# Output projection in two fp16 halves with two blocks interleaved, and VectorE's scan steps moved behind the mixing

**Trace summary.** One profiled execution on the slowest core, in us unless ns is written; L12 is line 12 of the kernel. 1 busy time (PEld: TensorE's weight loads), 2 busy tenths in 40 slices (PEclk: granted clock), 3 DMA queues, 4 the chain that ended last, 5 costly groups with the idle time before them and its releaser, 6 DMA issues.

```text
span 1420.6 us, 16076 instructions
## 1 busy us (share of the span) xinstructions
PE 1235.8 (87%) x5453; PEld 631.9 (44%) x5453; DVE 810.5 (57%) x1193; ACT 715.3 (50%) x977; POOL 427.6 (30%) x451
## 2 busy tenths in 40 slices
PE   2785657999999998999899999999999988987997
PEld 0342423445345454545345454545445534553442
DVE  6855765555564756656564756665564543564333
ACT  4253445455664376535564386536654455425334
POOL 0062713304602082204702083205511262105200
PEclk9876768999999999999999999999999998997998
DMA  7116342201832057201831056302831072201102
GB/s 266 55 53 224 119 158 60 60 30 42 283 90 71 1 168 226 59 30 61 278 84 59 0 191 203 88 1 92 273 75 45 14 261 77 75 30 60 30 1 88
DMA packets 83168, 144.81 MB, mean 102 GB/s; under 512 B 25504, under 2 KB 58288, under 8 KB 80944
## 3 DMA queue, kind: packets, MB, share of 16 engines
q1 hardware_dynamic: 69392, 109.46, 24.3%
q0 software_dynamic: 12288, 34.68, 7.5%
q10 hardware_dynamic: 1440, 0.05, 0.1%
HBM read 92.19 MB, written 51.98 MB: 101 GB/s over the span
## 4 chain that ended last, share of the span: by engine, by line
PE 42%; issue 17%; POOL 12%; DVE 11%; ACT 10%; DMA 7%; SPq 1%; ACTq 0%; DVEq 0%; POOLq 0%
PE c_ps L812 12%; POOL rows L1695 7%; PE c_ps L636 6%; PE c_ps L637 6%; PE c_ps L638 6%; DMA x<-in_x 4%; POOL yg L1636 2%; POOL gate_p L1693 2%; PE b_ps L783 2%; PE b_ps L784 2%; ACT decay L1004 1%; DMA rows<-rows_sb,idx_a 1%; DVE decay L1431 1%; DVE d_rhs L1470 1%; PE c_ps L801 1%
## 5 line engine op out<-in xcount | busy, mean ns | idle before, releaser
L812 PE MATMUL c_ps<-u_xs,out_w 128*128 128x512 f32 x512 | 229.6, 601 | 4.2 <-ACT gr L1044 3.7
L636 PE MATMUL c_ps<-xn,in_w 128*128 128x512 f16 x448 | 171.5, 383 | 12.7 <-ACT gr L1044 11.4
L637 PE MATMUL c_ps<-xn,in_w 128*128 128x512 f16 x448 | 171.1, 382 | 0.0
L638 PE MATMUL c_ps<-xn,in_w 128*128 128x512 f16 x448 | 170.8, 381 | 0.0
L1695 POOL DMA_INDIRECT rows<-rows_sb,idx_a x128 | 150.8, 1178 | 33.5 <-issue 28.8
L1636 POOL DMA_INDIRECT yg<-y_rows,idx_c x128 | 147.7, 1154 | 37.8 <-issue 36.9
L812 PEld LDWEIGHTS c_ps<-u_xs,out_w 128*128 128x128 f32 x512 | 97.2, 192 | 120.4 <-issue 105.4
L1063 ACT ACTIVATE gr<-c_ps,out_b 128x512 f32<-128x512 f32 x64 | 44.0, 687 | 202.1 <-PE c_ps L812 202.1
L636 PE MATMUL a_ps<-decay,in_w 128*128 128x512 f16 x256 | 105.0, 410 | 32.9 <-ACT u_xs L982 17.6
L1615 POOL TENSOR_TENSOR rs<-gv,cst 128x4 f32<-128x4 f32 (+1 forms) x11 | 15.0, 1363 | 371.4 <-DVE gv L1297 371.4
L1666 POOL TENSOR_TENSOR w_own<-w_end,cst 128x256 f32<-128x256 f32 x16 | 10.0, 622 | 349.5 <-DVE w_end L1444 349.5
(11 more groups left out here) (215 smaller groups left out, 2370.6 us busy)
## 6 DMA issues: line engine op xcount, KB each, us to landing
xp<-rows SPq DMA_DIRECT2D x16, 1092.0 KB, 7.4
xa<-in_x SPq DMA_DIRECT2D x8, 2048.0 KB, 9.7
y_rows<-xp SPq DMA_DIRECT2D x16, 1024.0 KB, 4.6
x<-in_x SPq DMA_DIRECT2D x28, 512.0 KB, 5.2
rows_sb<-c_rows SPq DMA_DIRECT2D x56, 256.0 KB, 4.6
out<-x SPq DMA_DIRECT2D x28, 512.0 KB, 3.0
xn<-in_in_w SPq DMA_DIRECT2D x1, 2048.0 KB, 7.8
rows<-rows_sb,idx_a POOLq DMA_INDIRECT x128
```

The source lines that it names most:

```text
L636: nc.tensor.matmul(out, w[:, 0, kt, cols], hi[kt], start=kt == 0, stop=False)
L637: nc.tensor.matmul(out, w[:, 0, kt, cols], lo[kt], start=False, stop=False)
L638: mm = nc.tensor.matmul(out, w[:, 1, kt, cols], hi[kt], start=False, stop=kt == KT - 1)
L812: mm = nc.tensor.matmul(c_ps[c_bank(c, use)][:, :], out_w[:, kt, m * P:(m + 1) * P], u[:, kt, :], start=kt == 0, stop=kt == KT - 1)
```

**Old kernel.**

| what | value |
|---|---|
| time, median of 3 runs | 1422.36 us (1421.32 to 1423.3) |
| the profiled execution | 1422.41 us, span 1420.6 us |
| PE busy | 1235.8 us (87%) |
| DVE busy | 810.5 us (57%) |
| ACT busy | 715.3 us (50%) |
| POOL busy | 427.6 us (30%) |
| mean granted TensorE clock | 0.932 |
| chain that ended last, by engine | PE 42%, issue 17%, POOL 12%, DVE 11%, ACT 10%, DMA 7% |

**Reference program.**

```python
xz = silu(in_proj_w @ gn(x) + in_proj_b)            # x_ssm, res, gate
xf = silu(depthwise_conv3(x_ssm))                   # per head: permuted tokens
dt, B_t, C_t = split(dbc_w @ xf + dbc_b)
y = selective_scan(xf, softplus(dt), A, B_t, C_t, D)  # then the inverse permutation
y = y * silu(gate) + res                            # u in the kernel
x = x + silu(out_proj_w @ y + out_proj_b)           # the projection that is changed
x = x + (last_w @ gn(x) + last_b)
```

**Change tried.** out_w is split like the other weights into a high and a low fp16 half with one scale. u is formed in f32 in `gt` and scaled; ScalarE writes its high half (high_u, one slot later), VectorE its low half (low_u, one slot later; that of the last tile at the head of slot 4). TensorE makes three fp16 products in place of one f32 product, and blocks 0 and 1 of a half go together: tiles 0 to 2 of both, then tile 3 of both. The scale of u comes from a bound: VectorE reduces |y| of each head (y_bound), TensorE spreads it over the partitions (y_everywhere), VectorE works out the scale (u_scale). On VectorE alone, steps 1 and 2 of a head's scan stand behind the slot's mixing.

```diff
-                                scan_step(b, n, STEP_AT[slot - shift])
+                                if STEP_AT[slot - shift] not in behind:
+                                    scan_step(b, n, STEP_AT[slot - shift])
...
                         if c is not None:
                             mixing(c, n, slot)
+                        if b is not None and slot - shift in STEP_AT and STEP_AT[slot - shift] in behind:
+                            scan_step(b, n, STEP_AT[slot - shift])
...
# TensorE, mixing, slots 4 to 7
-                    for kt in range(KT):
-                        pe.wait_ge(s_u, ((c * NN + n) * KT + kt + 1) * 2)
-                        mm = nc.tensor.matmul(c_ps[c_bank(c, use)][:, :], out_w[:, kt, m * P:(m + 1) * P], u[:, kt, :],
-                                              start=kt == 0, stop=kt == KT - 1)
-                    mm.then_inc(c_ready, 1)
+                    if m == 1:
+                        return
+                    group = (0, 1) if m == 0 else (m,)
+                    for part in ((0, KT - 1), (KT - 1, KT)):
+                        for mm in group:
...
+                            for kt in range(*part):
+                                pe.wait_ge(s_ulo, (c * NN + n) * KT + kt + 1)
+                                nc.tensor.matmul(out, out_w[:, 0, kt, cols], u[:, 0, kt, :], start=kt == 0, stop=False)
+                                nc.tensor.matmul(out, out_w[:, 0, kt, cols], u[:, 1, kt, :], start=False, stop=False)
+                                last = nc.tensor.matmul(out, out_w[:, 1, kt, cols], u[:, 0, kt, :], start=False, stop=kt == KT - 1)
...
# ScalarE
+            def high_u(c, n, m):
...
+                act.wait_ge(s_u, nm * 2 + 2)
...
+                nc.scalar.activation(u[:, 0, m, :], gt[:, m % 2, :], ACT.Identity, scale=u_in[:, 0:1]).then_inc(s_uhi, 1)
...
# VectorE
+            def y_bound(b, h):
...
+                V.tensor_reduce(y_abs[:, h:h + 1], xp[:, h, :, 0:DH], AX.XY, ALU.max, apply_absolute_value=True).then_inc(s_yabs, 1)
...
+            def low_u(c, n, m):
+                dve.wait_ge(s_uhi, (c * NN + n) * KT + m + 1)
+                V.scalar_tensor_tensor(u[:, 1, m, :], gt[:, m % 2, :], u_in[:, 0:1], u[:, 0, m, :], ALU.mult, ALU.subtract).then_inc(s_ulo, 1)
...
# VectorE, mixing
+                    if m:
+                        low_u(c, n, m - 1)
                     dve.wait_ge(*c_done(c, use))
                     dve.wait_ge(*c_done(c, use - C_TR + C_RES))
-                    V.tensor_tensor(u[:, m, :], u[:, m, :], rt[:, m % 2, :], ALU.add).then_inc(s_u, 2)
+                    V.tensor_tensor(gt[:, m % 2, :], gt[:, m % 2, :], rt[:, m % 2, :], ALU.add).then_inc(s_u, 2)
                 else:
                     m = slot - KT
+                    if m == 0:
+                        low_u(c, n, KT - 1)
...
+                if b is not None and not alone(b):
+                    y_bound(b, 1)
...
-            run(dve, prologue, front, mixer(scan_step, mixing, late, fill, norm_stats), tail, fin)
+            run(dve, prologue, front, mixer(scan_step, mixing, late, fill, norm_stats, behind=(1, 2)), tail, fin)
```

More of the change, by code:

```diff
@@ L135, in build @@
         in_w = sb("in_w", [P, 2, KT, 3 * C], F16)
-        out_w = sb("out_w", [P, KT, C])
+        out_w = sb("out_w", [P, 2, KT, C], F16)
         last_w = sb("last_w", [P, 2, KT, C], F16)
-        w_max = sb("w_max", [P, 3])
-        w_in = sb("w_in", [P, 3])
-        w_back = sb("w_back", [P, 3])
+        w_max = sb("w_max", [P, 4])
+        w_in = sb("w_in", [P, 4])
+        w_back = sb("w_back", [P, 4])
+        b_max = sb("b_max", [P, 1])
+        z_max = sb("z_max", [P, 1])
+        y_abs = sb("y_abs", [P, NH])
+        y_max = sb("y_max", [P, 1])
+        u_back = sb("u_back", [P, 1])
+        u_in = sb("u_in", [P, 1])
+        o_back = sb("o_back", [P, 1])
+        y_diag = sb("y_diag", [P, P])
         dbc_w = sb("dbc_w", [P, KT, NH * NDBC])
@@ L208, in build @@
         u_xs = sb("u_xs", [P, 2 * (N + 2)])
-        u = u_xs[:, 0:KT * HALF].rearrange("p (k n) -> p k n", k=KT)
+        u = u_xs[:, 0:KT * HALF].bitcast(F16).rearrange("p (a k n) -> p a k n", a=2, k=KT)
         xs = u_xs[:, :].rearrange("p (a n) -> p a n", a=2)
-        dbc_t = u[0:P // 2 + NH * NDBC, 0, :]
+        dbc_t = u_xs[0:P // 2 + NH * NDBC, 0:HALF]
         gr = sb("gr", [P, 4 * HALF])
@@ L232, in build @@
                    xn[:, :, :, :].rearrange("p a k n -> p (a k n)").bitcast(F32).rearrange("p (k o) -> p k o", k=KT),
-                   yg[:, :, :])
+                   yg[:, :, :],
+                   x1[:, 0:NH, :].rearrange("p a n -> p (a n)").rearrange("p (k o) -> p k o", k=KT))
         w_split = ((in_w[:, 0, :, 0:C], in_w[:, 1, :, 0:C]), (in_w[:, 0, :, C:], in_w[:, 1, :, C:]),
-                   (last_w[:, 0, :, :], last_w[:, 1, :, :]))
+                   (last_w[:, 0, :, :], last_w[:, 1, :, :]), (out_w[:, 0, :, :], out_w[:, 1, :, :]))
         score_all = x1[:, NH:2 * NH, :]
@@ L247, in build @@
         ones16 = sb("ones16", [P, 2], F16)
-        w_diag = (gt[:, 1, 0:P], s_sb[:, 0, 0:P], s_sb[:, 0, P:2 * P])
+        w_diag = (gt[:, 1, 0:P], s_sb[:, 0, 0:P], s_sb[:, 0, P:2 * P], s_sb[:, 1, 0:P])
         a_ps = [psum(f"a_ps{n}") for n in range(A_BANKS)]
@@ L257, in build @@
         s_wp = sem("s_wp")
-        s_w = [sem(f"s_w{n}") for n in range(3)]
+        s_w = [sem(f"s_w{n}") for n in range(4)]
+        s_outhi = sem("s_outhi")
+        s_outlo = sem("s_outlo")
+        s_bmax = sem("s_bmax")
+        s_ball = sem("s_ball")
+        s_yabs = sem("s_yabs")
+        s_ydiag = sem("s_ydiag")
+        s_yall = sem("s_yall")
+        s_ymax = sem("s_ymax")
+        s_uhi = sem("s_uhi")
+        s_ulo = sem("s_ulo")
         s_wmax = sem("s_wmax")
@@ L327, in build @@
         s_res = sem("s_res")
+        s_yin = sem("s_yin")
+        s_yk = sem("s_yk")
         s_yg = [sem(f"s_yg{n}") for n in range(YG)]
@@ L460, in shifted, with mixer @@
             return isinstance(b, int) and b in (0, 1, NB - 1)
-        def mixer(scan_step, mixing, late, fill, stats=None, exps_early=False):
+        def mixer(scan_step, mixing, late, fill, stats=None, exps_early=False, behind=()):
             def mix(a0, b, c):
@@ L557, in store_y @@
                 sp.dma_start(dst, xp[:, h, :, 0:DH]).then_inc(s_yst[h], 16)
+                sp.wait_ge(s_yabs, b * NH + h + 1)
             def mix(a0, b, c):
@@ L564, in mix @@
                     repeat_c(b, 0)
-                    for m in range(KT):
+                    for m in range(NH, KT):
                         load_x1(b, m)
@@ L570, in mix @@
                     store_y(b, 0)
+                if isinstance(b, int) and b == 0:
+                    sp.wait_ge(s_outlo, 1)
+                    for m in range(NH):
+                        load_x1(b, m)
             def tail(a0, a, b, c):
@@ L600, in fin @@
                         store_result(c - 1, m)
+                if isinstance(a, int) and a == 0:
+                    sp.wait_ge(s_idx, 1)
+                    sp.dma_start(w_stage[3], t["out_w"].rearrange("(k p) o -> p k o", p=P)).then_inc(s_w[3], 16)
                 for m in range(KT + 1):
@@ L647, in weight_everywhere, with bias_everywhere, y_everywhere @@
                 pe.wait_ge(s_wdg, w + 1)
-                nc.tensor.matmul(b_ps[1][:, (w + 1) * P:(w + 2) * P], ones[:, :], w_diag[w], start=True, stop=True).then_inc(s_wall, 1)
+                nc.tensor.matmul(b_ps[1][:, w * P:(w + 1) * P], ones[:, :], w_diag[w], start=True, stop=True).then_inc(s_wall, 1)
+            def bias_everywhere():
+                pe.wait_ge(s_bmax, 1)
+                pe.wait_ge(p_out, norms(2, None)[2] + P_NORM)
+                nc.tensor.matmul(p_ps[:, 0:1], ones[:, :], b_max[:, :], start=True, stop=True).then_inc(s_ball, 1)
+            def y_everywhere(c):
+                pe.wait_ge(s_ydiag, c + 1)
+                if isinstance(c, int) and c == 0:
+                    pe.wait_ge(s_bmax, 2)
+                nc.tensor.matmul(p_ps[:, 0:P], ones[:, :], y_diag[:, :], start=True, stop=True).then_inc(s_yall, 1)
             def norm_mean(a0, c):
@@ L674, in chunk_sums @@
                 pe.wait_ge(s_drhs, b + 1)
+                after(pe, s_ymax, b)
                 pe.wait_ge(p_out, p_scan(b) + P_F)
@@ L712, in front @@
                     b = None
+                if isinstance(c, int) and c == 0:
+                    bias_everywhere()
+                if c is not None and a is None:
+                    y_everywhere(c)
                 if a is not None:
                     for m in range(KT):
+                        if c is not None and m == 2:
+                            y_everywhere(c)
                         if isinstance(a, int) and a == 0 and m >= 2:
@@ L735, in scan_step @@
                         weight_everywhere(2)
+                        weight_everywhere(3)
                 hb = b * NH + h
                 if isinstance(b, int) and hb == 0 and step == 2:
```

(105 more changed lines are left out.)

3 lines of the change are left out of this document (1 added, 2 removed).

**Effect.** Change in run time: +2.9%.

| | before | after |
|---|---|---|
| time, median (lowest to highest) | 1422.83 us (1421.32 to 1423.66) | 1463.16 us (1461.58 to 1466.12) |
| the profiled execution, its span | 1422.41 us, 1420.6 us | 1462.22 us, 1460.3 us |
| PE busy | 1235.8 us | 1200.7 us |
| DVE busy | 810.5 us | 899.9 us |
| ACT busy | 715.3 us | 762.8 us |

The changed kernel takes 1.029 times as long (95% interval 1.0271 to 1.031). TensorE is busy 35 us less and the kernel is 40 us longer.

The account below looks back on a forecast made before the run. TensorE was taken as the limit where the change acts: 1422 - 57 (projection) + 44 (low-half waits) + 12 (norm) + 12 (y_bound, u_scale) + 3 (weights, start) + 6 (clock) = 1442 us, range 1400 to 1466 us.

Parts of the forecast that it names:

- TensorE's saving: In each half's projection, three fp16 products replace one f32 product: 3.6 us less a half, 57 us over 16 halves.
- the last low half's place in the line: End of u: VectorE makes tile 3's low half behind steps 1 and 2; TensorE's wait gives back 44 us over 12 halves.
- the halves without them (four) keep their gain: Four halves lack both scan steps ahead of u's last low half; their projection saving was to stay whole.
- weights and start add 3 us: Added work for the weights and the kernel's start was to cost 3 us in all.
- y_bound (VectorE's reduction of |y|) and u_scale: Bound and scale of u on VectorE: 1.5 us a step on the path, 12 us in all.
- The clock: A lower granted clock behind the new gaps in TensorE's work was to cost perhaps 6 us.
- The later norm's mean: VectorE ends the second half about 3 us later, before the norm's sums: 2 us in each of 6 steps, 12 us.

**Why the direction was right and the size half.**

I forecast 1442 us (1400 to 1466); the kernel took 1463.16. The slowdown was forecast at 19 us and measured at 40.

**TensorE's saving held.** Three fp16 products for one f32 product were to make a half's projection 3.6 us shorter. In the last image, where no scan stands beside the mixing, it was 3.4 us: a half's projection takes 10.5 us instead of 13.9, and the stretch to the end is 7.1 us shorter. The Trainium skill, FP8 and Floating Point Precision, section TensorE Precision Notes, has true FP32 as four passes through the array: the trace agrees, with 0.87 us for an f32 product against 0.2155 us between fp16 products.

**The main cause: VectorE's order, together with the fp16 projection.** The forecast said that the low fp16 half of the last tile of u would stand behind step 1 and step 2 of the scan in VectorE's line, and TensorE would wait about 3.7 us in each of 12 halves, 44 us. TensorE waited 3.3 us twelve times and 41.4 us in all. With VectorE's scan steps put back ahead of the mixing and the fp16 projection kept the kernel took 1429.67 us, 33.5 of the 40.3 us less. With the steps moved and the projection left in f32 it took 1431.78 us, and its regular images were no longer than before: the f32 tile needs no ScalarE and VectorE instruction behind its sum, and the sum was early enough. Most of the loss needs both: apart, the two cost 6.8 and 9.0 us.

**What the order does.** The forecast blamed the last low half's place in the line. That was too narrow. With that low half made ahead of step 2, its twelve waits vanished, and the kernel still took 1456.26 us: TensorE waited 19.1 us more for m_blk (the operand of the scan's output product, made by step 2) and 17.5 us more for the norm's mean. In the traces VectorE waits for ScalarE's gates with step 1 ready behind them (8.65 us of work in the last 11 us of the gates; 10.93 us with the order undone), and whatever it does last in the half is late. That this idle time is the reason is a reading of the traces; steps 1 and 2 were not put back one at a time. The Trainium skill, TensorE: Matmul & The Clock Gate, section Architectural detail, calls VectorE a strict FIFO. The trace agrees: the low half's inputs were ready at 657.40 us and it started at 661.39, behind two instructions that it does not need.

**The step that failed first: "the halves without them (four) keep their gain".** In the first halves of images 0 and 6 the scan steps come two slots later, and behind the mixing they end after TensorE wants m_blk for the scan's output, in slot 7. It waited 8.0 us in each. Image 6 was to be about 2 us shorter and was 9.4 us longer. With the order changed and the projection in f32 these two images were 6.8 and 6.5 us longer. Nor would the old order have kept the gain there: with it, step 1 stands ahead of the last low half in these two halves, TensorE waited 5.2 us in each, and image 6 was still 4.7 us longer. Only the two halves of the last image kept their gain.

**The second: "weights and start add 3 us".** Image 0's first gate product starts 15.2 us later. The order has no part in it (16.2 us with the order undone). In VectorE's line, before image 2 is projected, stand now the maximum of out_w (2.28 us), its low half (2.34 us) and two reductions of y (2.29 us each), and that front (the projection of image 2) began 6.3 us later. Then TensorE waited 5.4 us for z_max, the bound for the scale of u, a one-column instruction behind two tiles' convolution, with the front's products queued behind that wait; the front was 8.9 us longer. With z_max made at the head of that front the kernel took 1458.86 us, 4.3 us less with intervals that overlap: the first gate product came 8.5 us earlier, but the gates behind it took 5.6 us longer.

**Terms that offset each other.** y_bound (VectorE's reduction of |y|) and u_scale were priced at 12 us together; with y_bound's reduction made small the kernel took 1461.27 us, 1.9 us less and within the spread. u_scale was not tested apart. The clock was priced at 6 us; behind eight of the twelve 3.3 us gaps the granted clock fell to its lower level for a while (mean 0.63 over one window of 4 us), and 7 to 13 products started late, most of them 0.43 us apart instead of 0.22. That is 1.3 to 2.7 us a gap and 13.7 us in all. Five of the six second-half projections of images 0 to 5 took 15.6 to 16.0 us, the one without a slow stretch 14.2 us. The later norm's mean was priced at 12 us as an effect of the order. TensorE's wait for it grew by 9.0 us, but with the order undone it was longer still (42.9 us, against 29.2 before the change), so the order alone does not make it. Images 1 to 4 came out 4.0 us longer on average, against the 4 to 5 us that the terms made of it: that match is in part luck.

**Where the saving went without the order.** With the order undone the kernel was 6.8 us slower than before the change. In its trace the later start costs 16.2 us and image 6 4.7 us; the other images give 13 us back. Images 1 to 5 were 1.1, 1.6, 0, 0.6 and 2.4 us shorter than before, not 7. In their halves TensorE still waits 1.2 to 1.6 us, now for the low half of tile 2: it has to pass the reduction, m_blk and tile 3's product in VectorE's line (its high half was ready at 643.90 us, it started at 647.74). And in the second half VectorE has 2.5 us of work in each output slot, so that the norm's mean is no earlier. Moving the next image's statistics to the first half changed nothing (1428.76 us against 1429.67): TensorE waited there instead. Not tried: the start and the late scan steps mended together, step 1 or step 2 put back alone, and less work for VectorE instead of moved work.

**What to carry to other kernels.**

Splitting an f32 product takes a quarter of its time from TensorE and puts two instructions behind the last operand; price the chain from that operand's sum to the product, through every in-order list on the way, before counting the saved passes. Where a long instruction has its inputs ready and a short one must still wait, look at both places. In the regular halves here the long step behind the short one left VectorE idle and cost 3.3 us a half, and ahead of it 1.2 to 1.6 us; in the halves with late scan steps both places cost, 8.0 us behind and 5.2 us ahead. And when a wait vanishes and the time does not, look which other product now waits for the same engine: it may be the engine that is late, and not the instruction.

**What the runs showed of the hardware.**

A gap of 3.3 us in TensorE's work, with the granted clock at 1.00 over the 25 us before it, was followed in eight of twelve halves by 7 to 13 late starts, most of them 0.43 us apart, the lower level; in the other four, image 0's second half among them (14.2 us for the projection), the clock was 1.00 for the next 4 us too. A reduction over 2048 elements took 2.29 us when it took the maximum along the rows into one result (y_bound) and 3.65 us when it summed eight values, 256 elements apart, into each of 256 results (step 2). The operation, the stride and the number of results all differ, and no run parts them.
